# A mixture-of-experts block on one core: the order of the second expert product's output halves

### What is the reference?

```python
# grouped: 64 groups of 32 tokens, 256 wide; 128 experts (32 x 4 sets), 32 hidden values each
perm = (logits == max over the group's tokens)              # picks a token per expert
dispatched = einsum('bgtd,bgtes->bgesd', grouped, perm)
inner = relu(einsum('bgesd,desf->bgesf', dispatched, f1) + bias)
intermediate = einsum('bgesf,esfd->bgesd', inner, f2)       # the second expert product
out = einsum('bgesd,bgtes->bgtd', intermediate, perm)
```

### What does the change do?

Before, half 0 of the contraction ran between the expansions and half 1 of all rounds behind them. Now each round's half 1 comes right behind its half 0, and expansions 2 and 3 follow the contractions of rounds 0 and 1. `interT_b`, 64 groups x 128 experts, now begins where `f1_early` (weights of rounds 0 and 1) does and reaches 16 KB a partition into `dispT`: over half 0 of experts 0 to 63, which rounds 0 and 1 read. The numbering of the result banks, of the copies and the places of the activations among them follow the new order.

```diff
+        f1_early_from = at[0]
         f1_early = place("f1_early", 2, 2, GROUP, FF)
-        dispT_from = at[0]
         dispT = place("dispT", 2, EXPERTS, NG)
         assert at[0] <= v_bd_from
-        at[0] = dispT_from
+        at[0] = f1_early_from
         interT_b = place("interT_b", NG, EXPERTS)
...
                 for m in (2 * rnd, 2 * rnd + 1):
-                    n = 8 * half + m
+                    n = 4 * rnd + 2 * half + m % 2
...
             expand(0)
             expand(1)
-            contract(0, 0)
-            expand(2)
-            contract(0, 1)
-            expand(3)
-            contract(0, 2)
-            contract(0, 3)
             for rnd in range(4):
+                contract(0, rnd)
                 contract(1, rnd)
+                if rnd < 2:
+                    expand(rnd + 2)
...
             s = PAIR_BANKS[n % 3][jp]
             eng.wait_ge(filled[s], MIX0[s] + n // 3 + 1)
-            first = 16 * (n % 8) + 8 * jp
-            copy(interT[n // 8][:, :, first:first + 8], bank[s].rearrange("p (e g) -> p g e", e=8)).then_inc(copied[s], 1)
+            first = 32 * (n // 4) + 16 * (n % 2) + 8 * jp
+            copy(interT[n // 2 % 2][:, :, first:first + 8], bank[s].rearrange("p (e g) -> p g e", e=8)).then_inc(copied[s], 1)
...
                 take_contracted(act, nc.scalar.copy, n, 0)
-                if n in (1, 3):
-                    odd_experts(n // 2 + 2)
+                if n in (3, 7):
+                    odd_experts(n // 4 + 2)
...
                 take_contracted(dve, nc.vector.tensor_copy, n, 1)
-                if n in (1, 3):
-                    even_experts(n // 2 + 2)
+                if n in (3, 7):
+                    even_experts(n // 4 + 2)
```

### Where does the old version spend its time?

The page is one execution under the profiler, slowest core; times in us unless marked ns, Lnnn a source line. Parts: engine busy times, 40 slices in busy tenths (PEclk is TensorE's granted clock), DMA queues, the critical chain, the costliest instruction groups (busy, mean ns, idle before and its releaser), DMA issues.

```text
span 263.1 us, 7666 instructions
## 1 busy us (share of the span) xinstructions
PE 243.1 (92%) x3160; PEld 207.0 (79%) x3160; DVE 182.0 (69%) x401; ACT 128.5 (49%) x243; POOL 79.9 (30%) x99
## 2 busy tenths in 40 slices
PE   6899889999999999999999999999868797989995
PEld 5799578998887998887899888777545586976662
DVE  4657725787758687857877976978896443766764
ACT  2453544355545536554454646587455322763331
POOL 4942401224511133621021593474593000000000
PEclk9999999999999999999999999999999999999999
DMA  6923969630059540037501714906999600002222
GB/s 194 351 40 101 302 178 176 200 115 2 0 122 192 170 141 23 1 76 173 75 2 22 301 24 121 181 4 129 189 194 219 230 5 2 5 0 64 89 92 81
DMA packets 35895, 30.17 MB, mean 115 GB/s; under 512 B 21286, under 2 KB 31766, under 8 KB 35862
## 3 DMA queue, kind: packets, MB, share of 16 engines
q1 hardware_dynamic: 33718, 29.41, 45.4%
q10 hardware_dynamic: 2144, 0.29, 0.7%
HBM read 23.28 MB, written 4.35 MB: 105 GB/s over the span
## 4 chain that ended last, share of the span: by engine, by line
PE 78%; DVE 10%; issue 3%; ACT 3%; DMA 3%; POOL 1%; SPq 1%; ACTq 0%; POOLq 0%
PE bank L378 22%; PE bank L368 19%; PE bank L699 6%; PE bank L472 5%; PE bank L454 4%; PE bank L731 4%; PE bank L535 3%; PE bank L680 3%; DVE xn L1026 2%; PE bank L504 2%; PE bank L625 2%; PE bank L486 2%; PE bank L509 1%; PE bank L506 1%; DMA k_bd<-kT 1%
## 5 line engine op out<-in xcount | busy, mean ns | idle before, releaser
L1367 POOL TENSOR_TENSOR score<-score,row_max 128x512 f32<-128x512 f32 x16 | 16.8, 1052 | 69.9 <-DVE row_max L1055 69.9
L1001 DVE TENSOR_TENSOR xT_low<-bank,xT_high 128x512 fp32r<-128x512 f32 x32 | 20.6, 686 | 15.9 <-ACT xT_high L782 15.7
L782 ACT CAST xT_high<-bank 128x512 fp32r<-128x512 f32 x32 | 17.4, 595 | 12.3 <-PE bank L368 12.3
L942 ACT COPY dispT<-bank 128x512 f32<-128x512 f32 x30 | 16.0, 598 | 7.7 <-PE bank L626 7.5
L803 ACT COPY h<-bank 128x256 f32<-128x256 f32 x16 | 6.0, 374 | 25.2 <-DVE stat L1011 25.2
L368 PE MATMUL bank<-ident,x_sb 128*128 128x128 f32 x128 | 17.1, 276 | 0.5 <-ACT f_biasT L778 0.4
L1317 DVE COPY mixed<-bank 128x512 f32<-128x512 f32 x16 | 11.1, 692 | 8.5 <-PE bank L368 8.5
L778 ACT COPY mixed<-bank 128x512 f32<-128x512 f32 x16 | 9.4, 586 | 15.4 <-PE bank L368 15.4
L454 PE MATMUL bank<-k_bd,q_eo 128*32 128x128 f32 x512 | 16.1, 274 | 0.9 <-DMA k_bd<-kT 0.9
L368 PE MATMUL bank<-ident,interT_a 128*128 128x128 f32 x64 | 15.6, 285 | 0.9 <-DVE interT_b L751 0.9
L699 PE MATMUL bank<-inner_bd,f_sb 64*128 64x128 f32 x256 | 15.5, 275 | 0.7 <-issue 0.7
(11 more groups left out here) (158 smaller groups left out, 644.3 us busy)
## 6 DMA issues: line engine op xcount, KB each, us to landing
x_sb<-x SPq DMA_DIRECT2D x16, 512.0 KB, 5.5
f_sb<-L_ffn_f SPq DMA_DIRECT2D x16, 256.0 KB, 10.2
v_bd<-v_scratch SPq DMA_DIRECT2D x16, 136.0 KB, 4.2
k_bd<-kT SPq DMA_DIRECT2D x16, 128.0 KB, 3.0
v_scratch<-v_sb SPq DMA_DIRECT2D x8, 256.0 KB, 2.2
f_early<-L_ffn_f SPq DMA_DIRECT2D x4, 512.0 KB, 5.4
f_late<-L_ffn_f SPq DMA_DIRECT2D x4, 512.0 KB, 6.7
out<-y_sb SPq DMA_DIRECT2D x16, 128.0 KB, 1.7
```

The source lines that it names most:

```text
L782: nc.scalar.copy(dst, bank[i][:, :]).then_inc(high_done[i] if done is None else done, 1)
L942: nc.scalar.copy(dispT[:, half, :, 4 * t:4 * t + 4], bank[k].rearrange("p (c e) -> p e c", c=4)).then_inc(copied[k], 1)
L1001: nc.vector.tensor_tensor(dst, bank[i][:, :], high_part.bitcast(F32), ALU.subtract).then_inc(copied[i], 1)
L1367: nc.gpsimd.tensor_tensor(rows, rows, row_max[:, t, :].unsqueeze(2).broadcast_to([P, 16, KEYS]), ALU.subtract).then_inc(shifted, 1)
```

### What were the times without the change?

| | |
|---|---|
| median of three runs | 264.53 us |
| profiled execution, its own time | 264.95 us |
| span of its trace | 263.1 us |
| TensorE matmul busy | 243.1 us (92%) |
| TensorE weight load busy | 207.0 us (79%) |
| VectorE busy | 182.0 us (69%) |
| ScalarE busy | 128.5 us (49%) |
| GpSimd busy | 79.9 us (30%) |
| TensorE's share of the chain that ended last | 78% |
| granted TensorE clock, all 40 slices | 9 tenths or more |

### Faster or slower?

The edit saved 0.56% of the run time.

The kernel takes 263.29 us (median; 264.38 us before in the same comparison), a ratio of 0.9944 with a 95% interval of 0.9923 to 0.9965: by the ratio 1.5 us quicker, 0.9 to 2.0, and 1.1 us between the two medians. The forecast was 0.4 us quicker and "within 1%"; the sign and the class came out, the size is about three to four times the forecast.

What follows compares the result with a forecast made beforehand. The prediction took TensorE's matmuls to bound the kernel, with idle pauses read as code loading. A new pause of 1.5 us less the old 0.68 and 1.20 gave -0.4 us: 264.1 us, range 263.1 to 265.3.

Steps and rivals of the forecast that it cites:

- the sign and the class: Whole kernel: 0.4 us quicker, and within 1% of the time before, the latter at a chance of 0.90.
- only TensorE's idle time moves: Between 206.96 and 233.73 us: matmuls, copies and tail stay; only three unexplained pauses of 1.31, 0.68 and 1.20 us can change.
- the edges fall 57 matmuls into the contraction and then at the end of expansion 2: Behind the first pause: no pause at the first of these code block edges, one of 1.5 us at the second.
- this one pause takes 1.5 us: End of expansion 2: block used up in 0.4 + 1.9 us, loading no sooner than 3.83 us, so 1.5 us waiting.
- the forecast of -0.4 us: Expert products: new pause of 1.5 us minus the old second and third pauses, 0.68 and 1.20 us.
- the first pause stays at 1.31 us: First pause in the expert products: unchanged by the new order, 1.31 us.
- The strongest case for slower: Expansions 2 and 3 both pause 1.8 us, 3.6 against 1.88 us: 266.2 us; slower by over 1% had chance 0.05.

### Why was the prediction right in kind and wrong in size?

The main cause of the gain: TensorE waits less for its own code. In the expert products it pauses where it has used up a block of code, about 127 matmuls with their weight loads, before the next block has come (at an edge, for short). Behind the first pause, which lies ahead of the changed code, the old order lost 0.68 + 1.20 = 1.88 us that way and the new one 0.45, in one profiled execution each; the difference of 1.43 us agrees with the 1.5 us (0.9 to 2.0) that the comparison measured. Three kinds of runs bear on it. With `interT_b` moved alone the time was 265.08 us against 264.59, ratio 1.0018 (0.999 to 1.0047). With the new order kept and its code shifted by 55 tiny transposes in idle places, the pauses grew from 1.43 to 2.78 us and the ratio to the kernel before went from 0.9944 to 1.0 (0.9974 to 1.0025), while in the trace the time ahead of the products grew by 0.05 us and that behind them not at all. With three quarters of the quick expansion matmuls left out, neither order paused for code between the products, and they took 18.56 us in the old order (after taking out 1.68 us at a lower clock) and 18.63 in the new.

Point by point, against what the prediction said:

- That only TensorE's idle time moves, by where the block edges fall: right. TensorE's busy time changed by 0.6 us in 243, and behind the last contraction it was 29.4 us in both.
- That the edges fall 57 matmuls into the contraction and then at the end of expansion 2: right. The pause after stands behind 119 matmuls of expansion 2, and 120 were forecast. No later pause was forecast and none came.
- That this one pause takes 1.5 us: here the step failed. It took 0.45 us, and these 1.05 us are what separates the forecast of -0.4 us from -1.43. The term was sized by a load that takes 3.83 us from when TensorE executes the first matmul of a block, as the third pause before had it. Here TensorE executed the edge at 210.92 + 57 x 3.77 / 64 = 214.28 us and the pause ended at 216.95, 2.67 us later. The trace shows an earlier start: in the kernel after, this block's instruction packet began at 214.5 us, where in the kernel before the third pause's began at 219.7, as the DMA views show (40 slices of 0.05 us; 213 to 215 us after, then 218 to 220 us before):

```profile
GB/s 0 0 0 0 0 0 0 0 0 0 0 0 0 0 0 0 0 0 0 0 0 0 0 0 0 0 0 0 0 0 328 0 0 0 0 0 0 0 0 0
GB/s 0 0 0 0 0 0 0 0 0 0 0 0 0 0 0 0 0 0 0 0 0 0 0 0 0 0 0 0 0 0 0 0 0 328 0 0 0 0 0 0
```

  The 3.83 us were 1.1 us from the edge to the packet and 2.7 from the packet to the pause's end; here they were 0.2 to 0.3 and 2.4. So about 0.9 us of the error is the earlier packet and 0.3 a quicker load. In the six executions with all expansions, the packet began 1.0 to 1.7 us behind the first matmul of a block wherever TensorE resumed from a pause. At fifteen edges that were passed without a pause (counted 127 matmuls on), it began in eleven between 0.7 us ahead of the edge and 0.7 us behind it, and in four 1.2 to 2.1 us behind it, one of them in the kernel after. The eleven are as they would be if code is read ahead of the array while matmuls are queued up; the four do not fit and stay unexplained. That the reading ahead is what starts the load early was not isolated by a run. The Trainium skill ("Advanced Engine Details and Errata", "Engine Queue Depths") gives TensorE a queue of 64 instructions, which would be such a lead; no run here counts the queue.
- That the first pause stays at 1.31 us: it stayed, but its length is no constant. The same code gave 1.31, 0.98 and 1.02 us in three executions.
- The strongest case for slower, pauses of 1.8 us at both later expansions: met in no run. With the code of the new order shifted by 55 transposes, the pauses behind the first did come to 1.04 and 0.36 us instead of 0.45, so the offset decides how much of the gain is left.

The Trainium skill ("Runtime: NRT & Kernel Launch", "Instruction fetch mechanics") says that code streams in blocks of 16 KiB, 256 instructions, and that the cost of crossing a block is mostly hidden. The first half agrees with the trace: 16.4 KB a packet, and edges every 126 to 127 matmuls with as many weight loads. The second half does not hold here: a crossing cost up to 2.1 us where quick matmuls filled the block.

What stays open: the old order, its code shifted by 73 tiny transposes, was to become as quick as the new one and did not (265.66 us, ratio 1.0039). Its later pauses vanished as forecast, but its first grew to 2.11 us, the clock fell behind it, which cost 1.57 us in the profiled execution, and its end came 1.04 us later, with an instruction packet among the last stores. So the gain can be taken away from the new order by the offset of its code, but it was not shown that the offset alone can give it to the old one.

### What carries over to other kernels?

Where TensorE sits idle with no semaphore to wait for, count the matmuls between the pauses. A constant count (126 to 127 here) with an instruction packet in each interval is how the limit by code showed here. Then mix quick matmuls with slow ones so that every block takes longer to run than to load (about 4 us here). Such a gain hangs on the offset of the code: any instruction added upstream moves the edges (55 transposes in idle places cost this kernel its whole lead), so look at the pauses again after every edit, at the kernel's end too, and do not credit the edit with what the offset did.

### What did the hardware show that was not expected?

- A pause of 2.11 us, ahead of which TensorE had been busy for 3.63 us, was followed, in the old order with 73 added transposes, by some 3 us at a granted clock of 0.50 (1.2 of 2.4 GHz): 32 contraction matmuls took 3.36 us instead of 1.99. With three quarters of the expansions left out the same fall came after 1.10 us of work between two waits of 1.09 and 1.35 us in the old order's execution, and did not come after the same waits (1.09 and 1.35 us) in the new order's. So a wait can cost about 1.6 us more behind it, in some executions and not in others.
- From the end of one pause to the end of the next, with one block between them, it was 3.44 to 4.26 us (209.39 to 212.83 us in the new order with 55 transposes; 213.98 to 218.24 us in the old). A block's loading time is not a constant, though nothing else used the DMA engines in these two intervals.
- With 73 tiny transposes added upstream, an instruction packet fell among the last stores, and the kernel ended 3.8 us after its last matmul instead of 2.7. One execution shows it; that the packet slowed the stores was not isolated.
